# An adapter and LoRA kernel: one low part of the last adapter taken earlier on VectorE, and the last output block finished and stored in two halves

## The diff under test

The first half of `lo_wc(7)`, the last adapter's, is made in the round of g = 1, after `finish(1, 2)` and ahead of `lo_yT(5)`. Before, it stood in the round of g = 2, between `router_parts(2)` and `turn(6)`. The second half stays where it was. The first half of `lo_wc(5)` stays where it was too. The last output block (g = 3, c = 3) is finished in two operations of 128x128, one for each batch, where one of 128x256 stood; SP stores the first half and ACT's queue the second, with a semaphore for each.

```diff
@@ program of SP
-            for c in range(C):
+            for c in range(C - 1):
                 sp.wait_ge(o_ready[c], PAIRS)
                 sp.dma_start(out[PAIRS - 1, :, c], o_sb[:, PAIRS - 1, c].rearrange("p b s -> p (b s)"))\
                     .then_inc(last_stored[c], 16)
+            store_last_half(sp, 0)
             for g in range(PAIRS - 1):
                 sp.wait_ge(stored[g], 16)
-            for c in range(C):
+            for c in range(C + 1):
                 sp.wait_ge(last_stored[c], 16)
@@ program of ACT
             exponent(PAIRS - 1)
             hi_tsT(PAIRS - 1)
+            store_last_half(act, 1)
@@ program of DVE
                 if ahead:
-                    lo_wc(2 * g + 3, (0,))
+                    if g == 1:
+                        lo_wc(2 * g + 3, (0,))
                     turn(2 * g + 2)
                     lo_wc(2 * g + 3, (1,))
...
                 for c in range(3):
                     finish(g, c)
+                if 2 * g + 5 == B - 1:
+                    lo_wc(2 * g + 5, (0,))
                 if ahead:
                     lo_yT(2 * g + 3)
...
-            finish(PAIRS - 1, 3)
+            dve.wait_ge(o_done[C - 1], PAIRS)
+            for i in range(2):
+                stt(out=o_sb[:, PAIRS - 1, C - 1, i], in0=ps_o[C - 1][:, i * S:(i + 1) * S], scalar=bias[:, C - 1:C],
+                    in1=xT_raw[:, B - 2 + i, C - 1, :], op0=ALU.add, op1=ALU.add).then_inc(last_half_ready[i], 1)
@@ new function
+        def store_last_half(queue, i):
+            queue.wait_ge(last_half_ready[i], 1)
+            queue.dma_start(out[PAIRS - 1, :, C - 1, i * S:(i + 1) * S], o_sb[:, PAIRS - 1, C - 1, i])\
+                .then_inc(last_stored[C - 1 + i], 16)
```

More of the change, by code:

```diff
@@ L104, in adapter_lora_kernel @@
         stored = [sem(f"stored{g}") for g in range(PAIRS - 1)]
-        last_stored = [sem(f"last_stored{c}") for c in range(C)]
+        last_stored = [sem(f"last_stored{c}") for c in range(C + 1)]
         warm_ready = sem("warm_ready")
@@ L146, in adapter_lora_kernel @@
         o_ready = [sem(f"o_ready{c}") for c in range(C)]
+        last_half_ready = [sem(f"last_half_ready{i}") for i in range(2)]
         HALF = C // 2
```

## The computation

```python
w = weight[adapter_ids]                        # 8 batches, each with its own 512 x 512 adapter
y = einsum('bij,bkj->bik', x, w)               # x is (8, 128, 512)
q = y[:, 107:127].mean(axis=1)
routing = softmax(q @ router_W.T + router_b)   # 8 experts
t = einsum('bsd,erd->bser', y, A)              # rank 16
out = x + y @ W.T + b + 2 * einsum('bser,eor,be->bso', t, B, routing)
```

## Baseline

| what | us |
|---|---|
| time, median of 3 runs (72.45 to 72.56) | 72.51 |
| the profiled execution's own time, and its span | 72.17, 70.5 |
| PE busy | 65.9 (94%) |
| DVE busy | 43.0 (61%) |
| ACT busy | 30.5 (43%) |
| DVE's waits for ACT before `lo_yT`: 2 waits, the longer one | 3.0, 2.3 |
| PE's weight load waits for `wc_lo` (L377): once in the span | 0.4 |
| a move of 64 KB of turned y (L171): two issues on ACT, six on SP | 1.55, 5.84 |
| first weight load and first matmul of `project_t(3)` start at | 58.62, 58.74 |
| four stores of 128 KB (L231), time of one issue, median | 0.38 |
| the same stores, from issue to landing, median | 1.9 |

### Profiler output for the unedited kernel

One profiled execution on the slowest core, in us unless ns is written; L12 is line 12 of the kernel. 1 busy time (PEld: TensorE's weight loads), 2 busy tenths in 40 slices (PEclk: granted clock), 3 DMA queues, 4 the chain that ended last, 5 costly groups with the idle time before them and its releaser, 6 DMA issues.

```text
span 70.5 us, 1142 instructions
## 1 busy us (share of the span) xinstructions
PE 65.9 (94%) x409; PEld 53.9 (76%) x409; DVE 43.0 (61%) x105; ACT 30.5 (43%) x62; POOL 1.2 (2%) x10
## 2 busy tenths in 40 slices
PE   2999989999999999999999999999999999999930
PEld 1332425743999988988988999888699999999920
DVE  1000022938999999779955999699554298250720
ACT  0800055487898993593036997300330330330000
POOL 5000000000000000000000000000000000000000
PEclk9999999999999999999999999999999999999999
DMA  0489999999999999999824014007230600600242
GB/s 0 112 265 384 358 387 409 417 405 414 409 407 412 407 409 405 409 409 402 333 64 104 9 42 107 0 0 298 47 88 19 151 3 9 284 14 0 69 154 74
DMA packets 7062, 15.30 MB, mean 217 GB/s; under 512 B 784, under 2 KB 3344, under 8 KB 7056
## 3 DMA queue, kind: packets, MB, share of 16 engines
q1 hardware_dynamic: 6624, 14.84, 56.2%
q10 hardware_dynamic: 432, 0.39, 2.1%
HBM read 12.08 MB, written 2.10 MB: 201 GB/s over the span
## 4 chain that ended last, share of the span: by engine, by line
PE 81%; DMA 8%; SPq 4%; issue 1%; DVE 1%
PE ps_o L556 32%; PE ps_t L556 8%; PE ps_o L573 8%; DMA wc_raw<-in_wcT_dram 8%; PE ps_y L516 5%; PE ps_y L539 4%; PE ps_y L538 4%; PE ps_y L540 4%; PE ps_yT L538 3%; PE ps_o L516 3%; PE ps_yT L540 3%; PE ps_yT L539 3%; PE ps_yT L549 3%; SPq L179 2%; SPq L184 1%
## 5 line engine op out<-in xcount | busy, mean ns | idle before, releaser
L556 PE MATMUL ps_o<-yT_hi,az_hi 128*128 128x256 f32 x64 | 18.1, 283 | 0.0
L556 PE MATMUL ps_o<-yT_lo,az_hi 128*128 128x256 f32 x64 | 17.8, 279 | 0.0
L556 PE MATMUL ps_o<-yT_hi,az_lo 128*128 128x256 f32 x64 | 17.8, 279 | 0.0
L556 PEld LDWEIGHTS ps_o<-yT_hi,az_hi 128*128 128x128 f32 x64 | 12.0, 188 | 0.1
L556 PEld LDWEIGHTS ps_o<-yT_hi,az_lo 128*128 128x128 f32 x64 | 12.0, 188 | 0.1
L556 PEld LDWEIGHTS ps_o<-yT_lo,az_hi 128*128 128x128 f32 x64 | 12.0, 188 | 0.0
L377 DVE TENSOR_TENSOR wc_lo<-wc_raw,wc_hi 128x1024 fp32r<-128x1024 f32 x10 | 11.9, 1211 | 0.1
L286 ACT CAST wc_hi<-wc_raw 128x1024 fp32r<-128x1024 f32 x10 | 10.0, 1052 | 0.0
L445 DVE SCALAR_TENSOR_TENSOR o_sb<-ps_o,rest_raw,xT_raw 128x256 f32<-128x256 f32 x16 | 7.1, 478 | 3.1 <-PE ps_o L573 3.1
L300 ACT ACTIVATE expd<-logit,nmax 128x8 f32<-128x8 f32 x8 | 2.3, 293 | 12.8 <-DVE nmax L427 12.8
L516 PE MATMUL ps_y<-wc_raw,xT_raw 128*128 128x512 f32 x16 | 7.4, 597 | 0.2 <-DMA wc_raw<-in_wcT_dram 0.2
(11 more groups left out here) (71 smaller groups left out, 111.9 us busy)
## 6 DMA issues: line engine op xcount, KB each, us to landing
wc_raw<-in_wcT_dram SPq DMA_DIRECT2D x16, 512.0 KB, 12.1
out_dram<-o_sb SPq DMA_DIRECT2D x3, 512.0 KB, 3.7
rest_raw<-in_rest_dram SPq DMA_DIRECT2D x2, 512.0 KB, 9.5
xT_raw<-in_xT_dram SPq DMA_DIRECT2D x2, 512.0 KB, 14.3
yT_raw<-y_turn SPq DMA_DIRECT2D x14, 64.0 KB, 2.1
xT_raw<-in_xT_dram SPq DMA_DIRECT2D x3, 256.0 KB, 6.7
out_dram<-o_sb SPq DMA_DIRECT2D x4, 128.0 KB, 1.9
rest_raw<-in_rest_dram SPq DMA_DIRECT2D x1, 278.0 KB, 7.6
```

Of the source, the lines that this page charges most:

```text
L556: last = mm(bank[:, 0:N2], stat[:, n, c, :], mov[pair][:, c].rearrange("p b s -> p (b s)"), start=(c == 0 and k == 0), stop=(stop and c == ...
```

## A guess before measuring

The prediction took PE to bound the kernel where the first part of the change acts. From 72.51 us it took 0.29 us for the hole and added 0.03 us for the tail: 72.25 us, range 72.02 to 72.50 us.

## Measured

The edit saved 0.79% of the run time.

The kernel after the change took 72.22 us, the one before 72.68 us (medians of 22 executions each, made together). The ratio, after to before, is 0.9921, 95% interval 0.9895 to 0.9947: 0.57 us faster, between 0.39 and 0.76 us. For this ratio, runs over 1.5% above the fastest of their kernel are left out, and both kernels have some, so the medians lie only 0.46 us apart.

The account below looks back on a forecast made before the run.

Parts of the forecast that it names:

- the main mechanism: In y_split(7), the first half of lo_wc(7) moves into DVE's idle time, the second ends about 0.7 us earlier, PE doesn't wait.
- two terms: The sum's parts: minus 0.29 us for PE's hole in y_split(7), plus 0.03 us for the tail.
- One hole of 0.29 us: At c = 2 of y_split(7), PE loses 0.29 us to the second half of lo_wc(7), its one hole there; this closes.
- The low part of y slips by 0.4 us and nobody notices: lo_yT(5) on DVE slips by about 0.4 us and still ends well before project_t(2) asks for it.
- The gain survives the t of the last pair: At project_t(3), no wait opens for lo_yT(7), since DVE's work before it comes about 0.6 us earlier as well.
- The tail costs 0.03 us: Last block in two halves: plus 0.03 us, from a later second half, a smaller transfer and one more semaphore.
- Two of the prediction's parts: At the tail, the second half is ready 0.13 us later; its halved transfer saves about 0.2 us at most.
- The third: At the tail, slower small rows lessen the transfer's saving and one more semaphore eats some; no separate size given.
- The feared cost of an issue on ScalarE: At the tail, ACT's issue costs 0.4 us more than SP's, giving 72.75 us if halves transfer no faster; slower: chance 0.10.

## Afterwards

### Why the prediction came out as it did

The forecast was 72.25 us against 72.51, so 0.26 us faster. Measured: 0.57 us faster (0.39 to 0.76) at first and, in a repeat beside the kernel before, 0.36 us (ratio 0.9951, interval 0.9916 to 0.9986). The direction and the main mechanism were right; the gain was sized too small, in two terms. That the measured 72.22 us lies so near the forecast time is luck: the kernel before took 72.68 us beside it and not 72.51, and the larger gain made up for that.

**The main cause.** TensorE makes the y of batch 7 in four blocks, c = 0 to 3. It needs one half of the last adapter's low part at c = 0 and the other at c = 2, and it waited for them, because VectorE made both halves too late. With the first half made in VectorE's idle time ahead of the low part of y of batch 5, these holes in TensorE's work close: from the start of t of pair 2 to the start of its first output block it is 4.38 us, where it was 4.82 us in the first trace of the kernel before. The kernel with this move alone had 4.39 us there. Its time, 0.999 of the kernel before (0.9953 to 1.0028), did not show the gain. What showed it in time was a pair with 0.60 us of useless work added on VectorE just ahead of the disputed place: 73.02 us in the old order, 72.43 us in the new one, 0.65 us apart by the ratios to the kernel before (1.0092, interval 1.0063 to 1.0122, and 1.0003, interval 0.9962 to 1.0043), and 0.67 us apart in that stretch of the traces.

**"One hole of 0.29 us": the step that failed.** The prediction read the hole at c = 2, where the list of waits had a row, and took it for the only one. There was another of 0.13 us ahead of c = 0, for the other half: the first matmul came 0.27 us after the logits, and 0.14 us after them once the half was early. The term was 0.42 to 0.44 us in that trace and not 0.29. With the second half made right behind the first, which stayed late, the hole ahead of c = 0 stayed and the one at c = 2 went (4.72 us in that stretch, where the old order took 5.00 us with VectorE equally late), so these are two waits with a price each.

**The hole was taken for a constant.** Both holes together are 0.11 to 0.61 us over four executions of the old order (4.50, 4.64, 4.82 and 5.00 us, less the 4.39 us without holes), 0.35 us in the mean. They follow VectorE's idle time ahead of the low part of y of batch 5 nearly one for one: 0.42, 0.52, 0.69 and 0.90 us. That idle time is the wait for the blocks of y of batch 5, which DMAs move. When those blocks land later, everything that VectorE does behind them is later. The new order takes the adapter's half in that very time, and in three executions without extra work it had no hole. The mean of 0.35 us and the tail's 0.10 us make 0.45 us, within the intervals of both measurements of the whole change (0.57 us and 0.36 us).

**"The low part of y slips by 0.4 us and nobody notices": right.** Measured from the start of the low part of y of batch 4, it slipped by 0.35 us (2.71 us before, 3.06 us after), and nothing waited for it: from the start of t of pair 1 to that of pair 2 it took 14.14 us before and 14.15 us after. After the change the second half of the adapter's low part ended 0.55 us ahead of its matmul and 0.33 us ahead of the weight load for that matmul. With 0.60 us of extra work put there, TensorE lost 0.25 us (4.64 us against 4.39): the new order has room for about 0.35 us more of lateness on VectorE, and not for 0.6.

**"The gain survives the t of the last pair": right.** The last wait was expected to stay closed, since VectorE's work for batch 7 would move forward too. The low part of y of batch 7 ended 0.19 us ahead of the first matmul of t before (58.55 and 58.74) and 0.49 us ahead of it after (58.04 and 58.53), and t started 7.08 us after the first output block of pair 2 in both kernels.

**"The tail costs 0.03 us": wrong in sign.** It gained 0.10 us: 3.07 us from the start of the last matmul to the end, against 3.15 to 3.17 us in every kernel with the whole store. Two of the prediction's parts were right: the last issue came 0.13 us later, as forecast, and from its start to the end of the span it took 0.23 us less (2.34 us with 128 KB, 2.11 us with 64 KB), where about 0.2 us at most was allowed. The third was not: the term of plus 0.03 us kept about 0.1 us for slower small rows and one more semaphore, and nothing in the trace costs that. The feared cost of an issue on ScalarE, 0.4 us more, did not come: it took 0.36 us there and 0.33 us on SyncE. The 1.55 us on the same queue, from which it was worked out, spans two moves of turned y and the time between them; one such issue takes 0.55 to 0.63 us, and it belongs to another kind of transfer. By the Trainium skill, "DMA: Bandwidth & Descriptors", section "Anatomy of one DMA — SWDGE (gpsimd) path", a DMA issued from GpSimd has a fixed part of about 2.0 us and a part that grows with the bytes. The stores here are issued by SyncE and ScalarE, and a half landed in 1.6 us in all, less than that fixed part alone; the price of the GpSimd path would be too high for them.

**The second queue was needed.** With both halves stored from SyncE, one after the other, the tail took 3.24 us, longer than with the whole store. Its second issue ended 1.18 us after VectorE's start on the last block; with two queues ScalarE's had ended 1.00 us after it. The Trainium skill says on the same page, section "Issuing engines are not separate DMA queues", that a second issuing engine saves only the time that the sequencer takes to initiate the transfer, usually small beside the transfer. The traces agree: the issue ended 0.18 us later on the one queue, and the tail was 0.17 us longer. Here those 0.17 us are more than the 0.10 us that the split gained.

What stays open: by time alone the parts don't add up to the whole. The move alone took 0.999 of the kernel before and the split tail alone 1.0034 (0.9988 to 1.0081), the whole 0.9921 and 0.9951. In the traced executions they do add up, once the start is taken off. From the start of t of pair 0 to the end of the execution it took 54.34 and 54.24 us in the kernel before, 54.01 us with the tail alone (with the smallest holes of the old order), 53.97 us with the move alone, and 53.89 and 53.90 us with both. The traced execution of the move alone started 0.30 to 0.59 us later than those of the kernel before, with nothing changed there; whether the others of that kernel started late too isn't known, since one was traced. How much of the first measured 0.57 us lies above the 0.45 us of the traces can't be told either, since the interval covers both.

### What to carry to other kernels

When one engine waits for a tile that another makes in pieces, look at the distance between starts at every piece, also where the list of waits has no row. A wait that hangs on a DMA has no fixed size: take it from several executions, or fill the waiter's idle time with work that doesn't depend on that DMA, as here. Where a gain is smaller than the scatter of the time, add the same known work to both orders at the disputed place: the order with slack swallows part of it, and the difference becomes large enough to time.

### What the runs showed of the hardware that was not expected

SP needed between 2.99 and 3.49 us to issue the same four moves of 64 KB, turned y of batch 5, from one execution to the next. DVE's idle time at their arrival followed it (0.42 us with 2.99, 0.90 us with 3.48), and from there PE's hole. The timeline of SP, first the shortest and then the longest in the old order:

```profile
39.71 2.99 SPq L172 DMA_DIRECT2D yT_raw<-y_turn  x4
```

```profile
39.98 3.48 SPq L172 DMA_DIRECT2D yT_raw<-y_turn  x4
```

It is a single issue that varies. In the second of these two executions the chain of work that ended last passes through it; the columns are start and duration:

```profile
40.56 1.60 SPq L172
...
42.85 2.10 DMA yT_raw<-y_turn
```

It began 0.58 us after the first of the four and took 1.60 us, where the median of all fourteen such issues is 0.60 us. In the two traces of the kernel before the longest one took 1.40 us (four in 3.27 us) and 1.20 us (four in 3.09 us), in the first trace of the kernel after 1.31 us (3.19 us). It was the second of the four in each of these; in the execution with 2.99 us it was the third, with 1.11 us. The other three issues take 1.87 to 1.89 us together throughout, with the gaps between them. What holds that issue up was not found.

The start differs more than the change is worth: `project_t(0)` began between 17.83 and 18.46 us in the ten traces, 0.63 us apart, with no work moved ahead of it.
